# A two-layer SSM and mixture-of-experts kernel: gathered expert rows transposed by SBUF-to-SBUF transfers instead of TensorE, and 79 expert blocks instead of 80

## What was changed

The transposes of the gathered rows leave TensorE, and their copy leaves VectorE. SyncE instead issues for each block one transposing DMA from xg to xgt. It does so four blocks ahead: the transfer for block n + 4 is issued before the store of block n, after the gather of n + 4 has landed and h3 of block n is done. The first four wait for the end of the shared expert on TensorE. xgt grows from 2 to 4 buffers, and xg shrinks from 8 to 6. A gather now waits for the transposing transfer that frees its buffer instead of for TensorE. NB is 79 instead of 80.

```diff
-NB = LANES * LROWS
+NB = 79
...
-        xg = [sb(f"xg{i}", 24 + 2 * i if i < 4 else 144 + 2 * i, 1024) for i in range(8)]
-        xgt = [sb(f"xgt{i}", 56 + 2 * i, 1024) for i in range(2)]
+        xg = [sb(f"xg{i}", 24 + 2 * i if i < 4 else 144 + 2 * i, 1024) for i in range(6)]
+        xgt = [sb(f"xgt{i}", 56 + 2 * i if i < 2 else 152 + 2 * i, 1024) for i in range(4)]
...
                 for i in range(8):
                     e.wait_ge(bss[i].s, bss[i].at(8 + i))
+                def rows_turned(n):
+                    e.wait_ge(xgl[n % 6].s, xgl[n % 6].at(n))
+                    if n >= 4:
+                        e.wait_ge(pe.s, pe.at("h3", n - 4))
+                    xtl[n % 4].up(e.dma_start_transpose(
+                        out=xgt[n % 4][:, :].rearrange("p (a b) -> p a b", a=8), in_=xg[n % 6][:, :]), n)
+
+                e.wait_ge(pe.s, pe.at("zsh", 15, 1))
+                for n in range(4):
+                    rows_turned(n)
                 for n in range(NB):
                     b = n % LANES * LROWS + n // LANES
+                    if n + 4 < NB:
+                        rows_turned(n + 4)
                     e.wait_ge(ac.s, ac.at("ye", n))
                     e.wait_ge(dv.s, dv.at("ye", n))
                     yds[n % 3].up(e.dma_start(out=yd[b * 128:(b + 1) * 128, :], in_=ye[n % 3][:, :]), n)
...
-                e.wait_ge(pe.s, pe.at("xgt", NB - 1))
+                e.wait_ge(pe.s, pe.at("h3", NB - 1))
...
                 def rows_in(n):
                     b = n % LANES * LROWS + n // LANES
-                    if n >= 8:
-                        e.wait_ge(pe.s, pe.at("xgt", n - 8))
-                    xgl[n % 8].up(e.indirect_dma_start(
-                        out=xg[n % 8][:, :], out_offset=None, in_=xn1d[:, :],
+                    if n >= 6:
+                        e.wait_ge(xtl[(n - 6) % 4].s, xtl[(n - 6) % 4].at(n - 6))
+                    xgl[n % 6].up(e.indirect_dma_start(
+                        out=xg[n % 6][:, :], out_offset=None, in_=xn1d[:, :],
...
-                def xg_out(n):
-                    e.wait_ge(pe.s, pe.at("xgt", n))
-                    if n >= 2:
-                        e.wait_ge(pe.s, pe.at("h3", n - 2))
-                    dv.up(e.tensor_copy(xgt[n % 2][:, :], PB[0][:, :]), "xgt", n)
...
-                def rows_tr(n):
-                    e.wait_ge(xgl[n % 8].s, xgl[n % 8].at(n))
-                    if n == 0:
-                        e.wait_ge(dv.s, dv.at("base", 15, 1))
-                    else:
-                        e.wait_ge(dv.s, dv.at("xgt", n - 1))
-                    for k in range(8):
-                        inst = e.transpose(PB[0][:, k * 128:(k + 1) * 128], xg[n % 8][:, k * 128:(k + 1) * 128], identb[:, :])
-                    pe.up(inst, "xgt", n)
-
                 def expert_h(n, j):
                     ln = n % LANES
                     if j == 0:
                         e.wait_ge(w13l[ln].s, w13l[ln].at(n))
-                        e.wait_ge(dv.s, dv.at("xgt", n))
+                        e.wait_ge(xtl[n % 4].s, xtl[n % 4].at(n))
+                        if n == 0:
+                            e.wait_ge(dv.s, dv.at("base", 15, 1))
                         if n >= 2:
                             e.wait_ge(ac.s, ac.at("se", n - 2))
...
-                        inst = mm(PS[1 + 2 * j + n % 2][:, :], xgt[n % 2][:, k * 128:(k + 1) * 128],
+                        inst = mm(PS[1 + 2 * j + n % 2][:, :], xgt[n % 4][:, k * 128:(k + 1) * 128],
                                   w13s[ln][:, j * 4096 + k * 512:j * 4096 + (k + 1) * 512], k == 0, k == 7)
...
-                rows_tr(0)
                 for n in range(NB):
                     expert_h(n, 0)
-                    if n + 1 < NB:
-                        rows_tr(n + 1)
                     expert_h(n, 1)
```

More of the change, by code:

```diff
@@ L289, in emit_program @@
         w2l = sigs("w2_landed", 4)
-        xgl = sigs("xg_landed", 8)
+        xgl = sigs("xg_landed", 6)
+        xtl = sigs("xgt_landed", 4)
         yds = sigs("y_stored", 3)
@@ L591, in _ @@
                             weights2(n)
-                        for n in range(2, 8):
+                        for n in range(2, 6):
                             rows_in(n)
@@ L602, in _ @@
                 for n in range(NB):
-                    if n + 8 < NB:
-                        rows_in(n + 8)
+                    if n + 6 < NB:
+                        rows_in(n + 6)
                     if n + 4 < NB:
@@ L1383, in _ @@
                     e.wait_ge(bss[i].s, bss[i].at(8 + i))
-                xg_out(0)
                 for n in range(NB):
-                    if n + 1 < NB:
-                        xg_out(n + 1)
                     e.wait_ge(pe.s, pe.at("h3", n))
```

## The computation

```python
def _L1_ffn_ref(x, gate_w, w1, w2, w3, ws1, ws2, ws3):   # x (8*2048, 1024), 16 experts, top 4
    weights, indices = _gate(xt, gate_w)                 # 4 experts of each token, with weights
    c = jnp.zeros((T, N_EXPERTS)).at[jnp.arange(T)[:, None], indices].add(weights)
    h1 = jnp.einsum('td,edi->tei', xt, w1)               # w1, w3: (16, 1024, 512)
    h3 = jnp.einsum('td,edi->tei', xt, w3)
    a = jax.nn.silu(h1) * h3
    y = jnp.einsum('tei,eid,te->td', a, w2, c)           # w2: (16, 512, 1024)
    z = jax.nn.silu(xt @ ws1) * (xt @ ws3) @ ws2         # shared expert
    return y + z

xn = _layernorm(x)
x = x + _L0_attn_ref(xn, ...) + _L0_ffn_ref(xn, ...)     # layer 0
xn = _layernorm(x)
x = x + _L1_attn_ref(xn, ...) + _L1_ffn_ref(xn, ...)     # layer 1
```

## Where the time went without the edit

| | before |
|---|---|
| median of 3 runs | 2041.72 us (2039.62 to 2052.0) |
| profiled execution | 2052.83 us |
| its span on the slowest core (core 3) | 2051.3 us |
| spans of the eight cores | 1985.9 to 2051.3 us |
| PE busy | 1857.4 us (91%) |
| DVE, ACT, POOL busy | 902.8, 414.9, 519.6 us |
| matmuls on w13s (h1, h3) x1280 | 305.2 us |
| matmuls on w2s (y) x640 | 151.2 us |
| copies xgt<-ps on DVE x80 | 55.4 us, 692 ns each |
| chain that ended last | PE 75%, DMA 12%, DVE 4% of the span |

### Profiler output for the unedited kernel

One profiled execution on the slowest core, in us unless ns is written; L12 is line 12 of the kernel. 1 busy time (PEld: TensorE's weight loads), 2 busy tenths in 40 slices (PEclk: granted clock), 3 DMA queues, 4 the chain that ended last, 5 costly groups with the idle time before them and its releaser, 6 DMA issues.

```text
span 2051.3 us, 29067 instructions; the slowest of 8 cores (1985.9 to 2051.3 us)
## 1 busy us (share of the span) xinstructions
PE 1857.4 (91%) x9569; PEld 874.4 (43%) x9569; DVE 902.8 (44%) x1642; ACT 414.9 (20%) x634; POOL 519.6 (25%) x645
## 2 busy tenths in 40 slices
PE   5886799889999999999999979997999899999467
PEld 2432344334445444444444434443555455554223
DVE  4463355445542355555522595432444334444012
ACT  3422022212211122222210321100222122222000
POOL 1013122211200011111100201054455444442433
PEclk9997899999999999999999989998999999999779
DMA  9578867999875468889764898079494936535855
GB/s 209 114 168 139 220 115 124 137 136 131 113 154 141 126 95 126 117 124 121 101 169 122 138 110 134 1 260 313 125 340 111 326 102 206 200 105 181 292 160 198
DMA packets 122366, 323.25 MB, mean 158 GB/s; under 512 B 38384, under 2 KB 38768, under 8 KB 117232
## 3 DMA queue, kind: packets, MB, share of 16 engines
q0 software_dynamic: 77328, 213.57, 56.3%
q1 hardware_dynamic: 42592, 103.64, 15.2%
q10 hardware_dynamic: 2304, 4.20, 0.5%
HBM read 570.41 MB, written 113.25 MB: 333 GB/s over the span
## 4 chain that ended last, share of the span: by engine, by line
PE 75%; DMA 12%; DVE 4%; issue 3%; another core or an unknown queue 3%; ACT 1%; SPq 0%; DVEq 0%; POOL 0%; ACTq 0%; POOLq 0%
PE ps L1413 70%; DMA xad<-xt 4%; DMA strm<-strm 3%; DMA based<-xz 3%; PE ps L1417 2%; DMA w13s<-w13d,widx 2%; PE ps L1811 2%; DVE ht L1156 1%; PE ps L1833 1%; DMA xt<-x 1%; ACT xn L644 0%; PE ps L1661 0%; DVE bt L1407 0%; DVE lnst L847 0%
## 5 line engine op out<-in xcount | busy, mean ns | idle before, releaser
L1413 PE MATMUL ps<-xta,strm 128*128 128x512 bf16 x2048 | 488.3, 382 | 18.1 <-DMA strm<-strm 14.2
L1413 PE MATMUL ps<-w13s,xgt 128*128 128x512 bf16 x1280 | 305.2, 382 | 10.8 <-DMA w13s<-w13d,widx 8.1
L1413 PEld LDWEIGHTS ps<-xta,strm 128*128 128x128 bf16 x2048 | 200.7, 98 | 263.7 <-issue 26.5
L1078 DVE TENSOR_TENSOR qt<-ps,wbc 128x512 bf16<-128x512 f32 x256 | 177.1, 692 | 212.7 <-PE ps L1417 171.1
L745 ACT ACTIVATE sil<-ps 128x512 bf16<-128x512 f32 x256 | 152.9, 597 | 469.5 <-PE ps L1417 247.9
L1413 PE MATMUL ps<-wds,act 128*128 128x512 bf16 x1024 | 229.4, 383 | 0.5 <-DVE act L1086 0.5
L484 POOL DMA_DIRECT2D strm<-strm x128 | 67.9, 537 | 565.0 <-PE ps L1413 533.6
L1413 PEld LDWEIGHTS ps<-w13s,xgt 128*128 128x128 bf16 x1280 | 118.8, 98 | 128.3 <-issue 15.6
L1413 PE MATMUL ps<-w2s,aet 128*128 128x512 bf16 x640 | 151.2, 379 | 1.5 <-DVE aet L1398 1.5
L1413 PEld LDWEIGHTS ps<-wds,act 128*128 128x128 bf16 x1024 | 99.6, 99 | 118.2 <-issue 5.4
L1083 DVE TENSOR_TENSOR mt<-qt,sil 128x512 bf16<-128x512 bf16 x256 | 109.0, 426 | 63.7 <-DVE qt L1078 32.6
(11 more groups left out here) (241 smaller groups left out, 1993.0 us busy)
## 6 DMA issues: line engine op xcount, KB each, us to landing
strm<-strm POOLq DMA_DIRECT2D x128, 304.0 KB, 6.5
w13d<-w POOLq DMA_DIRECT2D x64, 512.0 KB, 10.2
yd<-ye SPq DMA_DIRECT2D x80, 256.0 KB
xt<-x SPq DMA_DIRECT2D x32, 512.0 KB, 13.1
w2d<-w POOLq DMA_DIRECT2D x32, 512.0 KB, 31.6
xad<-xt SPq DMA_DIRECT2D x16, 512.0 KB, 6.7
xf<-xad SPq DMA_DIRECT2D x16, 512.0 KB, 4.2
wds<-wd POOLq DMA_DIRECT2D x32, 256.0 KB, 8.5
```

Of the source, the lines that this page charges most:

```text
L1078: dv.up(e.tensor_tensor(qt[s][:, :], PS[2 + b][:, :], wbc[s][:, t], OP.mult), f"q{s + 1}", u, g)
L1413: return e.matmul(dst, lhsT, rhs, start=start, stop=stop)
```

## Timing with the edit

New time over old: 1.063, so slower.

The changed kernel takes 2179.45 us (median) where the kernel before takes 2044.3 us: a ratio of 1.063, with a 95% interval of 1.0556 to 1.0704, so 6.3% slower. The forecast was 2014 us, faster. The chip at times runs all cores of one die at a lower granted clock and some per cent longer, as in one of the four executions here (2320.21 us; the others took 2162.83 to 2181.83 us), and ratios and intervals are taken from the executions without it.

The account below looks back on a forecast made before the run. The prediction took TensorE to bound the expert blocks: 2041.7 us, less 41 us for transposes and one dropped block, plus 13 us (10 for later weights, 3 at the head), gives 2014 us, range 1998 to 2250.

Parts of the forecast that it names:

- TensorE sets the pace, and the transposes are worth 0.45 us a block: Expert blocks: TensorE busy 472.06 of 483.10 us; removing transposes in 79 blocks and dropping one block saves 41 us.
- a transposing transfer costs twice a plain store: Expert blocks: 256 KB transposed costs about twice a plain store's 0.72 us, so it fits in the mean.
- the term of 10 us for the bursts in which expert weights arrive: Expert blocks: transposing transfers do not fit beside bursts of new expert weights, so later weights add 10 us.
- 1.8 us a block as free: Expert blocks: DMA engines busy 300 of 483 us, so a 442 us stage leaves 142 us, 1.8 us a block.
- The head: a delay that would hide behind the weights, 3 us: Start of expert blocks: first rows turned after the last "based" store; mostly hidden behind the third block's weights, 3 us.
- The way to the other side: Expert blocks: a transfer holding engines or issuing queue 7 us gives 2112 us, 10 us near 2350; slower by over 1%: 0.38.

## Looking back

### Why the prediction was wrong

**TensorE sets the pace, and the transposes are worth 0.45 us a block: right.** In quiet stretches blocks now follow every 5.40 us instead of 5.85 us. With the transposing transfer replaced by a plain copy of the same rows (the blocks then work on rows that are not transposed), and all else as in the change, the kernel took 2022 us, a ratio of 0.9845 (0.9747 to 0.9944) to the kernel before, close to the forecast's 2014 of 2041.7 us.

**The step that failed: a transposing transfer costs twice a plain store, 1.44 us of all engines, and with it the term of 10 us for the bursts in which expert weights arrive.** The price was near only while no weights arrived: 1.85 us for each transfer in a quiet stretch of the changed kernel. In a burst of 86 us it was 7.1 us, and TensorE's waits in bursts came to 131 us instead of 10. Over the whole stage the DMA engines' time rose from 0.62 of 483 us (300 us) to 0.97 of 594 us (576 us), which is 276 us for 79 transfers, 3.5 us each: 2.5 us for the transfer's own packets, the rest because weight packets beside them lasted longer. The forecast had counted 1.8 us a block as free. The trace before had no row of such a transfer, and the estimate was taken from a plain store.

**The main cause of the 6.3%: transposing transfers beside the loads of expert weights.** TensorE waited 162.3 us for xgt in the profiled core, 31.7 us of it at the head and the rest wherever an expert's weights arrived; the issue of one transfer held SyncE for up to 28.9 us. With the weight loads left out after the first four blocks and the transposing transfers kept, the kernel took 2019.9 us (ratio 0.9905, 0.9872 to 0.9937), and the waits were 29 to 36 us, nearly all at the head. The kernel before, in a single run, gains only about 8 us by the same cut. So it takes both: transposing without weight loads costs nothing beyond the wait at the head, and neither do weight loads beside plain copies of whole rows.

**How much is the size of the packets and how much the transposing.** The transfer consists of 1024 packets of 256 bytes where a plain copy has 128 of 2 KB. Plain copies in pieces of 256 bytes took 2074 us, 52 us more than whole rows; the transposing transfers took 2179 us, 105 us more again. In a burst the engines moved 361 GB/s beside plain pieces and 156 GB/s beside transposing ones. Single packets show where it goes: 3.3% of the transposed packets take over 100 ns, against a median of 18 ns, and hold 103 of their 197 us, in a burst 30.9 of 36.3 us; hardly any plain packet of the same size does (0.00%). They stand in groups. Some stand without weights too (1.5% of the packets, 41 of 142 us, in the kernel without weight loads), and about a third of the groups in bursts end with a long weight packet, against 13% by chance. Halving the rows of the larger weight load from 16 to 8 KB brought little: 2187 us in the slowest core, where an unexplained slower pace of four cores adds to it, and in the other four spans 13 us shorter (2105 against 2119 us) with waits for xgt no shorter (137 against 130 us). So simple turn-taking with long packets is not the main part. That the engines wait for each other is a reading of the records and not shown. A transposing transfer also moves its rows to other partitions, which the plain pieces do not, and the runs do not tell the two apart.

The Trainium skill, "Advanced Engine Details and Errata", section X-Bar Transpose (TRN2), says that on this chip transposing DMAs run as fast as plain ones. The trace does not agree: 1.85 us of all engines for 256 KB in a quiet stretch and 2.49 us over the stage, against 0.70 us for the same rows copied plainly (128 packets of 2 KB at 87 ns, the mean of SyncE's copies and stores in that kernel, over 16 engines). The Trainium skill, "DMA: Bandwidth & Descriptors", section Latency and other measured facts, gives 261 GB/s for one kernel's transposing DMA. The trace shows less here: 262,144 bytes in 1.85 us are 142 GB/s, and in 2.49 us 105 GB/s.

**The head: a delay that would hide behind the weights, 3 us. Too small.** The first matmul of the stage started 27 us later (1440.0 against 1412.9 us), and the third block, for whose weights the kernel before had waited, 17 us later (1452.2 against 1434.8 us). So only 10 of the 27 us were hidden. The first transfer is issued after the last store of the stage before has landed, at 1422.9 us, and then needs 16.8 us beside the first weights. With the plain copy TensorE still waits 19 to 26 us at the same place, so most of this comes from where the transfer is issued, whatever its form.

**Bursts: 10 us for later weights. Wrong in kind.** In the profiled core the weights were not the ones to come late; the transfers beside them were. About 131 us of waits (162.3 - 31.7) came in 15 pieces. After twelve of them TensorE's granted clock was at 0.50 to 0.64 over the next 4 us, so that the first 24 matmuls took 6.8 to 8.1 us instead of 5.2 us, some 28 us in all; the granted clock fell from 0.99 to 0.88 in the mean over the stage. As an estimate from these rows, -41 us forecast, 17 at the head, 131 of waits, 28 by the clock and 11 given back in the tail come to 124 us, where the span grew by 123.4 us.

**The way to the other side was named, with the wrong reason.** The forecast allowed for slower (0.38) if a transfer cost 7 us or more at any time. It is cheap enough at most times and far too dear in bursts, 7.1 us in the one from 1496 to 1582 us; the buffers ahead cover some 16 us, and in a burst the chain hung on these transfers for 19 to 45 us at a time.

### What to carry to other kernels

Price a transfer of a new kind beside the traffic that it will meet, not beside a plain one of the same bytes in a quiet stretch: here 1.85 us of engine time in a quiet stretch became 7.1 us in a burst, and the mean share of the DMA engines said nothing of the bursts. Moving work from a busy TensorE to the DMA queues pays only if each single transfer lands within its slack in the worst stretch; a plain copy in the transfer's place tells in one run how much of a loss is the traffic and how much its form. Look also at which wait the first transfer stands behind, since the head of a stage has no buffers ahead.

### What the runs showed of the hardware that was not expected

- A transposing transfer of 128 x 1024 bf16 goes as 1024 packets of 256 bytes, with a median of 18 ns each; plain packets of 256 bytes take the same 18 ns in the median.
- Transposed packets at times stand for 0.1 us to several us in groups, 1.5% of them without weight loads, 3.3% with them and 13.4% within a burst; of plain packets of the same size 0.00% do. In a burst the engines' total rate was 156 GB/s beside them and 361 GB/s beside plain pieces.
- Issuing such a transfer held SyncE for 2.0 us in the median and up to 28.9 us in the changed kernel, and 1.3 us in the median without weight loads. The issue of a plain copy in whole rows took 0.47 us in the median, and in pieces of 256 bytes two issues of 0.64 us: outside bursts the issue time goes with the number of packets, not with the transposing.
- A wait of TensorE costs more than its length: the 24 matmuls after it took up to 8.1 us instead of 5.2 us at the lower granted clock (0.50).
